# A graph network on one core: edge passes with rings of four, and two tables where one was gathered

## The edit

`edge0` keeps the transposed x in SBUF and stores that (`xT_tab`) in place of the gathered rows; its index, line and x rings have four buffers instead of two; p1 is stored once. `edge1` loads the transposed x and transposes nothing of it, gathers p1 one step after the slots, has rings of four and shorter lags. `dense1` gathers p1 and q2 from two tables, with eight indirect transfers per group, and the norm runs a step later, with four buffers for `zs` and the statistics. Loops are unrolled by four, and by eight only in `dense2`.

```diff
-TURN = 8
+TURN = [4]
+def edge_cols(tab, k, u):
+
+    return tab[:, bass.ds((TURN[0] * k + u) * BATCH, BATCH)].rearrange("(c p) n -> p c n", p=P)
-        xs_tab = dram("xs_tab", (EPAD, D))
+        xT_tab = dram("xT_tab", (D, EPAD))
-        pq_tab = dram("pq_tab", (EPAD + 1, HID + D))
+        q2_tab = dram("q2_tab", (EPAD + 1, D))
...
 def edge0
-        idx = ring(2, "idx", [P, T, 4], I32)
-        line = ring(2, "line", [P, BATCH + 1], I32)
-        xs = ring(2, "xs", [P, T, D])
+        idx = ring(4, "idx", [P, T, 4], I32)
+        line = ring(4, "line", [P, BATCH + 1], I32)
+        xs = ring(4, "xs", [P, T, D])
+        xT = ring(4, "xT", [P, KD, BATCH])
-                pool.wait_ge(x_ps, upto(k, u, 2))
-                pool.wait_ge(xs_out[u], landed(k, u, 1))
+                pool.wait_ge(x_ps, upto(k, u, 4))
-            pipelined(pool, NB, [(gather, 0)])
+            pipelined(pool, NB, [(gather, 0), (put_slot, 0)])
-            pipelined(pe, NB, [(p, 4), (turn_rank, 2), (turn_x, 1)])
+            pipelined(pe, NB, [(turn_x, 0), (turn_rank, 1), (p, 4)])
+            def keep_xT(k, u):
+                act.wait_ge(x_ps, upto(k, u))
+                act.wait_ge(s_ok, upto(k, u, 4, KD))
+                act.wait_ge(xT_out[u], landed(k, u, 1, ring=4))
+                act.activation(xT[u][:], ps_x[u][:].rearrange("p (c n) -> p c n", c=KD),
+                               ACT.Identity).then_inc(xT_ok, 1)
+            def store_xT(k, u):
+                act.wait_ge(xT_ok, upto(k, u))
+                act.dma_start(edge_cols(xT_tab, k, u), xT[u][:]).then_inc(xT_out[u], 16)
-                act.dma_start(by_part(item_rows(pq_tab[:, 0:HID], k, u, BATCH)), p1[u][:]).then_inc(p1_out[u], 16)
-            pipelined(act, NB, [(store_xs, 1), (store_p1, 5), (hi, 3)])
+            pipelined(act, NB, [(keep_xT, 1), (store_xT, 2), (hi, 3), (store_p1, 6)])
-            pipelined(dve, NB, [(rows, 5), (scan, 2), (ranks, 1), (lo, 3)])
+            pipelined(dve, NB, [(ranks, 1), (scan, 2), (inverse, 2), (lo, 3), (rows, 5)])
...
 def edge1
-        slot = ring(2, "slot", [P, T], I32)
-        xs = ring(2, "xs", [P, T, D])
-        pg = ring(2, "pg", [P, T, HID])
+        slot = ring(4, "slot", [P, T], I32)
+        x = ring(4, "x", [P, KD, BATCH])
+        pg = ring(4, "pg", [P, T, HID])
+                sp.dma_start(x[u][:], edge_cols(xT_tab, k, u)).then_inc(x_in[u], 16)
-            pipelined(pool, NB, [(gather_slot, 0), (gather_p1, 0)])
+            pipelined(pool, NB, [(gather_slot, 0), (gather_p1, 1)])
-            def turn_x(k, u):
...
-            pipelined(pe, NB, [(q, 8), (turn_p, 2), (turn_x, 1), (h, 2)])
+            pipelined(pe, NB, [(turn_p, 1), (h, 1), (q, 4)])
-            pipelined(act, NB, [(store_q2, 9), (relu, 4), (x_hi_, 2), (s_hi_, 6)])
+            pipelined(act, NB, [(x_hi_, 0), (relu, 1), (s_hi_, 3), (store_q2, 6)])
-            pipelined(dve, NB, [(x_lo_, 0), (rows, 6), (s_lo_, 4), (keeps, 2), (scan, 2)])
+            pipelined(dve, NB, [(x_lo_, 0), (keeps, 1), (scan, 2), (s_lo_, 3), (rows, 5)])
...
 def dense1
-        pq = ring(4, "pq", [P, J, HID + D])
+        pg = ring(4, "pg", [P, J, HID])
+        qg = ring(4, "qg", ROWS)
-        zs = ring(2, "zs", ROWS)
+        zs = ring(4, "zs", ROWS)
+            def gather_p1(k, u):
                 pool.wait_ge(slot_in[u], landed(k, u, ring=4))
                 pool.wait_ge(h_ps, upto(k, u, 4, KH))
+                for j in range(J):
+                    pool.sem_inc(waited, 1)
+                    pool.indirect_dma_start(out=pg[u][:, j, :], out_offset=None, in_=p1_tab,
...
+            def gather_q2(k, u):
+                pool.wait_ge(slot_in[u], landed(k, u, ring=4))
                 pool.wait_ge(xb_ok, upto(k, u, 4))
                 for j in range(J):
                     pool.sem_inc(waited, 1)
-                    pool.indirect_dma_start(out=pq[u][:, j, :], out_offset=None, in_=pq_tab,
+                    pool.indirect_dma_start(out=qg[u][:, j, :], out_offset=None, in_=q2_tab,
...
-            pipelined(pool, NG, [(gather, 0), (add_x, 2), (root, 4)])
+            pipelined(pool, NG, [(gather_p1, 0), (add_x, 2), (gather_q2, 0), (root, 4)])
-            pipelined(act, NG, [(relu((0, 1)), 1), (norm, 3), (x_hi, 0), (store_x1, 3), (relu((2, 3)), 1)])
+            pipelined(act, NG, [(relu((0, 1)), 1), (norm, 4), (x_hi, 0), (store_x1, 4), (relu((2, 3)), 1)])
...
 def dense2
-        sb, ring, ps, S = tools(nc, ctx, "f_")
+        sb, ring, ps, S = tools(nc, ctx, "f_", 8)
```

More of the change, by code:

```diff
@@ L45, in ring @@
     def ring(self, name, n):
-        return [self.sem(f"{name}{u}") for u in range(n)] * (TURN // n)
+        return [self.sem(f"{name}{u}") for u in range(n)] * (TURN[0] // n)
     def two(self, name):
@@ L53, in clear, with tools @@
         self.nc.all_engine_barrier()
-def tools(nc, ctx, prefix):
+def tools(nc, ctx, prefix, turn=4):
+    TURN[0] = turn
     def sb(name, shape, dt=F32):
@@ L62, in ring @@
     def ring(n, name, shape, dt=F32):
-        return [sb(f"{name}{u}", shape, dt) for u in range(n)] * (TURN // n)
+        return [sb(f"{name}{u}", shape, dt) for u in range(n)] * (turn // n)
     def ps(name, width=512):
@@ L81, in pipelined @@
     top = max(lag for _, lag in stages)
-    head = TURN * (-(-top // TURN) + 1)
-    tail = head + (n - head) // TURN * TURN
+    head = TURN[0] * (-(-top // TURN[0]) + 1)
+    tail = head + (n - head) // TURN[0] * TURN[0]
     def peeled(steps):
@@ L88, in peeled @@
                 if 0 <= i - lag < n:
-                    stage((i - lag) // TURN, (i - lag) % TURN)
+                    stage((i - lag) // TURN[0], (i - lag) % TURN[0])
     peeled(range(head))
-    with eng.Fori(head // TURN, tail // TURN) as turn:
-        for i in range(TURN):
+    with eng.Fori(head // TURN[0], tail // TURN[0]) as turn:
+        for i in range(TURN[0]):
             for stage, lag in stages:
-                stage(turn + (i - lag) // TURN, (i - lag) % TURN)
+                stage(turn + (i - lag) // TURN[0], (i - lag) % TURN[0])
     peeled(range(tail, n + top))
 def item(k, u):
-    return TURN * k + u if isinstance(k, int) else None
+    return TURN[0] * k + u if isinstance(k, int) else None
 def upto(k, u, back=0, per=1, part=None):
@@ L108, in upto @@
     if isinstance(k, int):
-        return max(per * (TURN * k + u - back) + part, 0) if TURN * k + u >= back else 0
-    return per * TURN * k + per * (u - back) + part
+        return max(per * (TURN[0] * k + u - back) + part, 0) if TURN[0] * k + u >= back else 0
+    return per * TURN[0] * k + per * (u - back) + part
 def landed(k, u, before=0, n=1, ring=2):
-    value = TURN // ring * k + u // ring - before + 1
+    value = TURN[0] // ring * k + u // ring - before + 1
     return 16 * n * (max(value, 0) if isinstance(k, int) else value)
@@ L275, in _ @@
             table(p1_tab[EPAD:EPAD + 1, :], A["b1"].unsqueeze(0))
-            table(pq_tab[EPAD:EPAD + 1, 0:HID], A["b1"].unsqueeze(0))
-            table(pq_tab[EPAD:EPAD + 1, HID:HID + D], A["b2"].unsqueeze(0))
+            table(q2_tab[EPAD:EPAD + 1, :], A["b2"].unsqueeze(0))
             sp.wait_ge(const, 4)
@@ L370, in edge0 @@
         sem = S.sem
-        idx = ring(2, "idx", [P, T, 4], I32)
-        line = ring(2, "line", [P, BATCH + 1], I32)
-        xs = ring(2, "xs", [P, T, D])
-        keep = ring(2, "keep", [P, BATCH])
+        idx = ring(4, "idx", [P, T, 4], I32)
+        line = ring(4, "line", [P, BATCH + 1], I32)
+        xs = ring(4, "xs", [P, T, D])
+        xT = ring(4, "xT", [P, KD, BATCH])
+        keep = ring(4, "keep", [P, BATCH])
         ones = sb("ones", [P, BATCH])
         rank = ring(2, "rank", [P, BATCH])
-        sT = ring(2, "sT", [P, KD, BATCH])
+        sT = ring(4, "sT", [P, KD, BATCH])
         sT_r = [ring(2, "sT_hi", [P, KD, BATCH], F32R), ring(2, "sT_lo", [P, KD, BATCH], F32R)]
-        inv = ring(2, "inv", [P, T])
+        inv = ring(4, "inv", [P, T])
         p1 = ring(2, "p1", [P, T, HID])
-        ps_x = [ps("ps_x0"), ps("ps_x1")] * (TURN // 2)
+        ps_x = [ps("ps_x0"), ps("ps_x1")] * (TURN[0] // 2)
         ps_r = ps("ps_r")
-        ps_p = [ps("ps_p0", T * HID), ps("ps_p1", T * HID)] * (TURN // 2)
-        idx_in, line_in, xs_in = S.two("idx_in"), S.two("line_in"), S.two("xs_in")
-        slot_put, xs_out, p1_out = S.two("slot_put"), S.two("xs_out"), S.two("p1_out")
+        ps_p = [ps("ps_p0", T * HID), ps("ps_p1", T * HID)] * (TURN[0] // 2)
+        idx_in, line_in, xs_in = S.ring("idx_in", 4), S.ring("line_in", 4), S.ring("xs_in", 4)
+        slot_put, xT_out, p1_out = S.ring("slot_put", 4), S.ring("xT_out", 4), S.two("p1_out")
         ones_ok, waited, keep_ok, rank_ok, rank_ps = (sem(n) for n in (
             "ones_ok", "waited", "keep_ok", "rank_ok", "rank_ps"))
-        x_ps, s_ok, s_hi, s_lo, inv_ok, p_ps, p1_ok = (sem(n) for n in (
-            "x_ps", "s_ok", "s_hi", "s_lo", "inv_ok", "p_ps", "p1_ok"))
```

(107 more changed lines are left out.)

75 lines of the change are left out of this document (35 added, 40 removed).

## The program it belongs to

```python
# layer 0 (two SAGE steps)
agg1 = segment_sum(x[src], dst) * inv_deg
h    = relu(agg1 @ W1l.T + b1 + x @ W1r.T)          # 512 wide
agg2 = segment_sum(h[src], dst) * inv_deg
x    = layernorm(x + agg2 @ W2l.T + b2 + h @ W2r.T)
# layer 1 (edge network, node network)
msg  = relu(x[src] + edge_embedding(edge_attr))
u    = (x + segment_sum(msg, dst)) @ W_g1.T + b_g1
x    = layernorm(x + relu(layernorm(u) * ln_g + ln_b) @ W_g2.T + b_g2)
```

## Where the time went without the edit

| what | us |
|---|---|
| median of 3 runs | 3548.33 (3534.36 to 3550.67) |
| profiled execution | 3551.58 |
| its span | 3549.8 |
| TensorE busy in the span | 3135.3 (88%) |
| GpSimd busy | 2005.2 (56%) |
| VectorE busy | 2247.0 (63%) |
| ScalarE busy | 1661.8 (47%) |

### Profiler output for the unedited kernel

How to read it: one execution, slowest core, us unless ns; L and a number is a source line. 1 busy time by engine, 2 the same in 40 slices (tenths; PEclk the granted TensorE clock), 3 DMA queues, 4 the chain that set the end, 5 groups by cost and what they waited for, 6 DMA issues and landing times. The chain is left out here.

```text
span 3549.8 us, 69729 instructions
## 1 busy us (share of the span) xinstructions
PE 3135.3 (88%) x22651; PEld 2915.0 (82%) x22651; DVE 2247.0 (63%) x5287; ACT 1661.8 (47%) x2794; POOL 2005.2 (56%) x1972
## 2 busy tenths in 40 slices
PE   3666588887999999999999999788699999999997
PEld 2444488887999888988898889777699999999997
DVE  5666467765656555655565555466477777777776
ACT  0000133332433333433333333344388888888887
POOL 4556455553555555545555555344477777777774
PEclk7888899998999999999999999899899999999999
DMA  5877645555665556555655565255656666666653
GB/s 144 233 231 241 193 126 149 148 143 170 191 195 183 176 178 191 179 176 178 193 172 177 180 191 178 77 164 166 151 136 164 153 160 161 158 162 161 157 161 108
DMA packets 293646, 599.56 MB, mean 169 GB/s; under 512 B 89162, under 2 KB 167376, under 8 KB 293456
## 3 DMA queue, kind: packets, MB, share of 16 engines
q0 software_dynamic: 73696, 257.08, 29.0%
q10 hardware_dynamic: 94864, 192.70, 14.9%
q1 hardware_dynamic: 124896, 147.06, 14.2%
HBM read 403.50 MB, written 193.18 MB: 168 GB/s over the span
## 5 line engine op out<-in xcount | busy, mean ns | idle before, releaser
L860 ACT ACTIVATE d_hT_hi<-d_psH 128x512 fp32r<-128x512 f32 x392 | 234.7, 599 | 778.4 <-PE d_psH L146 778.4
L789 POOL DMA_INDIRECT d_pq<-pq_tab,d_slot x392 | 398.6, 1017 | 202.3 <-issue 164.7
L797 POOL TENSOR_TENSOR d_xb<-d_pq,d_x 128x1024 f32<-128x1024 f32 x98 | 234.2, 2390 | 474.5 <-DVE d_zs L900 474.5
L1169 POOL DMA_INDIRECT f_ag<-agg_tab,f_slot x392 | 398.9, 1018 | 168.5 <-issue 154.2
L889 DVE SCALAR_TENSOR_TENSOR d_hT_lo<-d_psH,d_hT_hi 128x512 fp32r<-128x512 f32 x392 | 269.9, 688 | 231.1 <-ACT d_hT_hi L860 230.1
L143 PE MATMUL d_psZ<-w2r_hi,d_hT_hi 128*128 128x256 f32 x1568 | 393.7, 283 | 0.0
L144 PE MATMUL d_psZ<-w2r_lo,d_hT_hi 128*128 128x256 f32 x1568 | 393.5, 283 | 0.0
L143 PE MATMUL d_psH<-d_xT_hi,w1r_hi 128*128 128x512 f32 x784 | 350.1, 447 | 0.0
L900 DVE TENSOR_TENSOR d_zs<-d_psZ,d_xb 128x512 f32<-128x512 f32 x196 | 135.5, 691 | 307.6 <-PE d_psZ L146 306.2
L144 PE MATMUL d_psH<-d_xT_lo,w1r_hi 128*128 128x512 f32 x784 | 314.9, 402 | 0.0
L144 PEld LDWEIGHTS d_psZ<-w2r_lo,d_hT_hi 128*128 128x128 f32 x1568 | 296.1, 189 | 8.2
(11 more groups left out here) (192 smaller groups left out, 9426.6 us busy)
## 6 DMA issues: line engine op xcount, KB each, us to landing
d_x<-in_x SPq DMA_DIRECT2D x98, 512.0 KB
x_tab<-d_x ACTq DMA_DIRECT2D x98, 512.0 KB, 5.7
f_x<-x_tab SPq DMA_DIRECT2D x98, 512.0 KB
out_rows<-f_o ACTq DMA_DIRECT2D x98, 512.0 KB, 3.4
p_tab<-e_p ACTq DMA_DIRECT2D x49, 512.0 KB
pq_tab<-e_p ACTq DMA_DIRECT2D x49, 512.0 KB
e_line<-in_dst_line SPq DMA_DIRECT2D x144, 128.5 KB
xs_tab<-e_xs ACTq DMA_DIRECT2D x49, 256.0 KB, 3.5
```

The lines of the kernel that those rows point to most:

```text
L789: pool.indirect_dma_start(out=pq[u][:, j, :], out_offset=None, in_=pq_tab, in_offset=at(slot[u][:, j:j + 1]), bounds_check=bound, oob_is_e ...
L797: pool.tensor_tensor(xb[u][:], pq[u][:, :, HID:HID + D], x[u][:], ALU.add).then_inc(xb_ok, 1)
L860: act.activation(hT[0][u][:, m, :], psH[m % 2][:], ACT.Relu).then_inc(h_hi, 1)
L1169: pool.indirect_dma_start(out=ag[u][:, j, :], out_offset=None, in_=agg_tab, in_offset=at(slot[u][:, j:j + 1]), bounds_check=bound, oob_is_ ...
```

## On the chip

The edit saved 3.5% of the run time.

The kernel after took 3417.67 us (median of 4 runs, 3416.71 to 3419.11) beside 3549.45 us before: a ratio of 0.9645, 95% interval 0.9617 to 0.9672.

A forecast was written before the change was run, and what follows sets the result against it. It took GpSimd to pace the first edge pass, TensorE nearly to bound the second, and GpSimd to become the node pass's bound. Sum: 3548 - 55 - 65 + 85, about 3513 us, range 3445 to 3590.

The forecast's parts named there:

- -120 us for the edges: First and second edge passes: savings of 55 us and 65 us, the two terms subtracted in the sum.
- +85 us for the node pass: Node pass: splitting the table doubles its gathers from four to eight, costing 60 to 125 us, taken as 85.
- the second set of gathers: Node pass: four more gathers per group, costing GpSimd about 5.4 us with inner gaps only, 6.1 us with all gaps.
- GpSimd's slack of 4.8 us: Node pass: GpSimd's wait of the addition for VectorE, 474.5 us or 4.8 us per group, available to absorb added gathers.
- The upper price of 6.1 us: Node pass: cost per group from 398.6 us busy and all 202.3 us of gaps over 98 groups.
- The node pass is bound by GpSimd: Node pass: GpSimd, which had slack, becomes the bound, and each group grows by 0.6 to 1.3 us.
- The further waits of 1 us per group: Node pass, slower case: GpSimd's waits for VectorE don't vanish wholly, adding a further 1 us per group.
- its way to a slower kernel: Whole kernel: gathers at full 6.1 us, remaining VectorE waits, half the edge savings, about 3600 us; chance of slower 0.23.
- 65 us out of 80 us: Second edge pass: TensorE idle time of 54 us plus transposes of roughly 25 us could go; 65 us taken.
- about 25 us without a row for it: Second edge pass: dropping the four transposes of x per batch saves roughly another 25 us.
- only the step as the reason: Second edge pass: slot gathers and p1 gathers a step apart no longer wait for each other, supporting the 65 us.
- the 55 us forecast: First edge pass: deeper rings, the row store no longer holding its buffer and one p1 store save 50 to 60 us.

## Looking back

### Why the prediction missed: the direction held, one stage's sum did not

**What made the kernel 132 us faster.** The first two edge passes lost 148 us (63.6 and 84.6 us by the stage starts in the two traces), and the node pass gave back only 17 us. The main cause is one pair of edits in the second edge pass, rings of four and the p1 gather a step behind its slots: with the step taken out that pass was 82 us longer, with rings of two 137 us longer. The prediction had -120 us for the edges and +85 us for the node pass: 3513 us, with a range whose low end was 3445 us. So the edge passes gave 28 us more than forecast, and the node pass cost 68 us less.

**Where the sum failed: the second set of gathers was priced too high.** The prediction set a price of 5.4 to 6.1 us per group against GpSimd's slack of 4.8 us, so each group of the node pass was to grow by 0.6 to 1.3 us, 60 to 125 us in all, and 85 us went into the sum. This step failed: the stage grew by 17 us, and the additions, one per group, lie 14.49 us apart where they lay 14.42 us apart. The slack was read rightly: of 474.5 us, all but 4.9 us went. But the second set took 392.8 us busy and 105.5 us of gaps, 498.3 us or 5.08 us per group; GpSimd's list shows four transfers of 1.0 us, three gaps of 0.30 us and one of 0.16 us. At that price the slack leaves 24 us, not 85. The upper price of 6.1 us was a misreading: of the 202.3 us of gaps it counts, only 164.7 us are issue, and 37.4 us are a wait for the very first slots, which a second set doesn't meet. GpSimd also lost 18.5 us of another wait, for VectorE's variance (33.7 to 15.2 us). So 498.3 - 469.6 - 18.5 = 10 us, and smaller rows make up most of the rest of the 17 us.

**The unroll had no term either.** It counts on top of that price. With two tables and the loops put back to eight, as before the change, the node pass takes 1486.3 us: 35.2 us more than before, already below the 60 us at the low end. Loops of four take off another 18.1 us, which gives the 17 us seen. Counted in the other order, loops of four alone take the node pass of the kernel before from 1451.1 to 1398.4 us, and two tables against one then cost 69 us (1468.2 against 1399.1 us), as GpSimd waits only 416.1 us for VectorE there instead of 474.5 us. Neither split is the only right one: TensorE with its stalls and GpSimd with its longer list overlap, and the longer one shows. The 69 us lie inside the forecast 60 to 125 us by luck, as by the prediction's own rule the smaller slack would have asked for more. The row of the stalls was there to be read: TensorE stood idle in nine places for 32.8 us with no releaser but "issue". Those places are a loop's turns apart: one stall ends at 1179.20 us, the next at 1297.01 us, 118 us or eight groups later, and a loop of ten turns, as TensorE's list has it there, goes back nine times.

**What a stall costs.** The 53 us that loops of four take off the kernel before are 32.9 us of idle time and 19.8 us of busy time, and a lower clock behind the stalls goes with the latter: the stage's granted clock is 0.97 with the stalls and 0.99 without. In the timeline before, TensorE idles for 3.47 us and the matmuls behind it run at 0.63 us in place of 0.39:

```profile
1179.20 1.11 PE L152 MATMUL d_psH<-ident,d_pq 128*128 128x128 f32 x4 [3.47 <-issue]
...
1180.54 0.63 PE L144 MATMUL d_psH<-d_xT_lo,w1r_hi 128*128 128x512 f32 x1
```

The view by windows gives a granted clock of 0.62 there, 0.74 in the next 3 us and then 1.00. From 1179.20 to 1183.00 us alone it is 0.50, the lower of the engine's two levels (1.2 GHz, not 2.4):

```profile
1176.00:1183.00 7.00, 3.80 (x12) 3.12 (x13) 2.85 (x9) 0.09 (x1) 5.09 (x5) 0.62 0.35 110
1183.00:1186.00 3.00, 3.00 (x16) 2.63 (x15) 0.69 (x1) 0.91 (x2) 2.39 (x3) 0.74 0.82 247
1186.00:1192.00 6.00, 6.00 (x46) 5.60 (x45) 3.55 (x6) 3.79 (x7) 0.16 (x1) 1.00 0.65 223
```

**What the stalls are.** The page's DMA queue for instructions (the larger of two) moved 2.31 MB in 141 packets before and 0.69 MB in 42 packets with loops of four alone. The kernel after moved 0.64 MB; with its loops put back to eight it moved 2.29 MB again, and its TensorE stalls returned. The traffic goes with the stalls in all four kernels; that the stall is the fetch itself is inferred from this, not timed. The Trainium skill has such a mechanism in "Runtime: NRT & Kernel Launch", section "Instruction fetch mechanics": a taken branch whose target isn't in the small window of held instructions forces a fetch before the engine can go on. The trace agrees with it so far as it goes, with stalls of 3.3 to 5.1 us where the loop of eight goes back; the loop of four goes back 21 times without one.

**The node pass is bound by GpSimd: held in the main.** Its slack, 474.5 us of waiting for VectorE, fell to 4.9 us, and one group read from the timeline takes 14.48 us of GpSimd's own list. The bound is not clean: with TensorE's stalls back, under loops of eight, the stage takes 18.1 us more and GpSimd waits 24.7 us for VectorE again. The further waits of 1 us per group, which the prediction feared in its way to a slower kernel, did not come. That way was also added up wrongly: with 3548 us, half of the 120 us of the edge passes, 1.3 us and 1 us per group for 98 groups, its terms make 3713 us and not 3600.

**The second edge pass: right in kind, 20 us too small.** Forecast was 65 us out of 80 us of TensorE's idle time and transposes. Measured: 84.6 us, of which 46.8 us are idle time and 37.8 us busy time. Putting the four transposes per batch back costs 17.8 us, where the prediction gave about 25 us without a row for it. The busy time fell in two parts: with the p1 gather back in the step of its slots it was 340.2 us, 23.7 us under the kernel before, and the last 14.2 us went with the waits; the clock, 0.95 before, was 0.96 there and is 0.97 after. What won the idle time is one pair of edits. With rings of four but the p1 gather in the same step as its slots the pass took 434.4 us, hardly less than before (437.1 us); with the step but rings of two it took 489.3 us; with both 352.5 us. Neither edit alone gains, and the prediction named only the step as the reason; the pair alone, without the other edits, was not tried. GpSimd's list before shows the wait that the step takes away, between the end of the slot gathers of a batch (632.12 us) and its p1 gather. The row names TensorE, but the transposes that this gather has to wait for, of the batch two before, had ended at 626.03 us, so what is left is the landing of the slots:

```profile
631.12 1.00 POOL L598 DMA_INDIRECT e_slot<-slot_tab,e_idx  x1 [0.30 <-issue]
634.69 1.10 POOL L607 DMA_INDIRECT e_pg<-p_tab,e_slot  x1 [2.57 <-PE e_ps_h L152]
```

The Trainium skill, "DMA: Bandwidth & Descriptors", section "Anatomy of one DMA — SWDGE (gpsimd) path", gives about 2 us of fixed cost for a transfer that GpSimd issues, most of it the receipt of the last write. The trace is near it: 2.57 us pass here for 512 bytes, with the 0.3 us gap included, and with the step left out the mean of 45 such waits was 3.0 us; no run splits the wait into its parts.

**The first edge pass: 63.6 us against the 55 us forecast.** The reasons named were the right ones: putting rings of two back cost 38.8 us and brought the index wait back (39.0 us of GpSimd's time between 90 and 380 us), and storing p1 twice again cost 10.8 us. If the two add, some 14 us are left, which no run splits between the new order and the stored transpose.

### What to carry to other kernels

Price added work by the gaps between its own instructions in a list, and leave out a wait that comes only once: here 0.3 to 1.0 us per group lay between 5.08 us and the price forecast, as much as the growth that was to be worked out. Before a sum is made, look for idle time that no semaphore ends and that returns once per turn of a loop: the loop body's size is a term of its own, and where TensorE was the bound, a stall cost its length and then the slow clock behind it. A gather that depends on another gather needs both a step between them and a ring deep enough to hold that step; in this kernel either alone gained almost nothing or lost. When an engine with slack is given more work, compare its whole list with the period that the stage will have after the rest of the change, not with the period of today.

### What the runs showed of the hardware that was not expected

The same 196 indirect transfers of the second edge pass took GpSimd 214.45 us before (1094 ns each) and 254.16 us after (1297 ns each), where they follow each other without a wait; with the transposes put back, which makes the pass slower, they took 229.56 us. In the node pass 392 of them took 1017 ns each before and 1016 ns after, also without a wait between them. Why they are dearer in the one stage was not tried.

The stall at the turn of a loop hit TensorE in the node pass (9 stalls, 32.8 us) and not the edge passes to any extent: TensorE's waits there have 1.6 us of "issue" in three places, and loops of four moved the two passes by 6 us together.
